# Turned scores, value products and back transposes one round later in a pipelined attention

### What does this kernel compute?

```python
scale = D ** (-0.5)                      # D = 8, H = 16
q = (query @ Wq + bq).reshape(B, Nq, H, D).transpose(0, 2, 1, 3)
k = (key_value @ Wk + bk).reshape(B, Nkv, H, D).transpose(0, 2, 1, 3)
v = (key_value @ Wv + bv).reshape(B, Nkv, H, D).transpose(0, 2, 1, 3)
attn = jnp.einsum('bhqd,bhkd->bhqk', q, k) * scale
attn = jnp.clip(attn, -CLAMP, CLAMP)
attn = jax.nn.softmax(attn, axis=-1)
...
x = jnp.einsum('bhqk,bhkd->bqhd', attn, v).reshape(B, Nq, Cq)
return x @ Wo + bo
```

### Which lines change?

One function takes the place of another for the first attention. In round t, the turned scores are now those of batches t - 2 (groups 2, 3) and t - 1 (groups 0, 1), the value products those of batch t - 3, the back transposes, normalisation and heads those of batch t - 4, the output product that of batch t - 5. The value products stand at the end of a round; the two shifts come after the first score phase and near the round's end. `outs` and `recip` have one buffer instead of two. The spread keys and queries are built from the placed copies (`ks`, `qs`) instead of the full arrays. There are 37 rounds instead of 35, and 8 instead of 4 ahead of the loop. The function has a second mode, without the clip, which isn't used here (`clamp` is true). Of the bodies, whose former text stands above, the diff below shows the new lines only.

```diff
...
-        def attend_clipped(tag, ctx, Q, K, V, sums, wo):
...
+        def attend_both_ways(tag, ctx, Q, K, V, nk, wo, dst, sums=None):
...
+            clamp = sums is not None
...
-            outs = [f32(f"outs{i}", [P, NG * P]) for i in range(2)]
-            recip = [f32(f"recip{i}", [P, H]) for i in range(2)]
+            outs = f32("outs", [P, NG * P])
+            recip = f32("recip", [P, H])
...
-            def over_rounds(eng, body):
-                for t in range(4):
-                    body(t, t)
-                with stepped(eng, 4, NB - 4, 4) as t:
+            def over_rounds(eng, body, last=NB + 5):
+                for t in range(8):
+                    body(t, t % 4)
+                with stepped(eng, 8, NB - 4, 4) as t:
                     for k in range(4):
                         body(t + k, k)
-                for t in range(NB - 4, NB + 3):
+                for t in range(NB - 4, last):
                     body(t, t % 4)
...
-                        wait(sp, s_first, b - 2)
+                            wait(sp, s_first, b - 1)
...
+                    def body(b, v):
+                        u = v % 2
+                        if has(b):
+                            if clamp:
+                                pool.wait_ge(s_place[v], (b - v) * 16 + 64)
+                            else:
+                                low_parts(b, v)
+                                pool.wait_ge(s_low, b + 1)
+                            wait(pool, s_second, b - 1)
+                            for part in range(2):
+                                i = pool.tensor_tensor(kd[u][part][:].bitcast(F32R),
+                                                       ks[v][part][:, 0:nk].unsqueeze(1).broadcast_to([P, HG, nk]),
+                                                       headsel[:].unsqueeze(2).broadcast_to([P, HG, nk]), ALU.mult)
+                            i.then_inc(s_kd, 1)
+                            wait(pool, s_first, b + 1)
+                            for part in range(2):
+                                i = pool.tensor_tensor(qd[u][part][:].bitcast(F32R),
+                                                       qs[v][part][:].unsqueeze(1).broadcast_to([P, HG, P]),
+                                                       headsel[:].unsqueeze(2).broadcast_to([P, HG, P]), ALU.mult)
+                            i.then_inc(s_qd, 1)
+                        if has(b - 2):
+                            wait(pool, s_pv, b - 3)
+                            pool.tensor_copy(vh[u][:, :, 0:8],
+                                             V[:, bass.ds(b * P - 2 * P, P)].rearrange("p (h d) -> p h d", h=H)).then_inc(s_vprep, 1)
+                    over_rounds(pool, body, NB + 2)
...
                     def body(t, v):
                         u = v % 2
+                        if has(t):
+                            pe.wait_ge(s_kd, t + 1)
+                            wait(pe, s_max, 2 * t)
+                        if has(t - 2):
+                            wait(pe, s_expB, t - 2)
+                        if has(t) or has(t - 2):
+                            score_phase(t, v, (0, 1), t - 2, (v - 2) % 4, (2, 3)).then_inc(s_first, 1)
+                        if has(t - 2):
+                            pe.wait_ge(s_inA, t - 1)
+                            pe.wait_ge(s_mrow, t - 1)
+                            shift(u, (0, 1)).then_inc(s_shA, 1)
+                        if has(t - 4):
+                            pe.wait_ge(s_outs, t - 3)
+                            for g in range(NG):
+                                i = pe.transpose(out_b[:, g * P:(g + 1) * P], outs[:, g * P:(g + 1) * P], ident[:])
+                            i.then_inc(s_back, 1)
+                        if has(t - 1):
+                            pe.wait_ge(s_mz, mz_steps * t)
+                            wait(pe, s_out, t - 5)
+                            pe.transpose(side_b[:, 0:P], mz[1 - u][:], ident[:]).then_inc(s_mt, 1)
+                        if has(t):
+                            pe.wait_ge(s_max, 2 * t + 1)
+                        if has(t - 1):
+                            pe.wait_ge(s_qd, t)
+                            wait(pe, s_expA, t - 1)
                         if has(t) or has(t - 1):
+                            score_phase(t, v, (2, 3), t - 1, (v - 1) % 4, (0, 1)).then_inc(s_second, 1)
+                        if has(t - 4):
+                            pe.wait_ge(s_heads, t - 3)
+                            pe.transpose(out_b[:, 0:P], heads[u][:], ident[:]).then_inc(s_ht, 1)
+                        if has(t - 5):
+                            pe.wait_ge(s_headT, t - 4)
+                            wait(pe, s_out, t - 5)
                             if has(t - 1):
                                 pe.wait_ge(s_mrow, t)
                             pe.matmul(side_b[:, P:P + D], headT[1 - u][:], wo[:], start=True, stop=True).then_inc(s_y, 1)
                         if has(t - 2):
+                            pe.wait_ge(s_inB, t - 1)
+                            shift(u, (2, 3)).then_inc(s_shB, 1)
+                        if has(t - 3):
+                            pe.wait_ge(s_vprep, t - 2)
+                            pe.wait_ge(s_expB, t - 2)
+                            wait(pe, s_headT, t - 3)
                             for g in range(NG):
+                                for j in range(HG):
+                                    i = pe.matmul(out_b[32 * j:32 * j + 32, g * P:(g + 1) * P], vh[1 - u][:, HG * g + j, :],
+                                                  probT[1 - u][:, g, j * P:(j + 1) * P], start=True, stop=True)
+                            i.then_inc(s_pv, 1)
                     over_rounds(pe, body)
...
                     def body(t, v):
                         u = v % 2
+                        if has(t - 2):
+                            act.wait_ge(s_shA, t - 1)
+                            wait(act, s_pv, t - 3)
+                            exps(u, 0).then_inc(s_expA, 1)
                         if has(t - 1):
+                            act.wait_ge(s_mt, t)
+                            wait(act, s_shB, t - 2)
                             for h in range(HG):
+                                i = act.activation(mrow[1 - u][:, h, :].bitcast(F32R), side_b[:, 0:P], ACT.Copy,
                                                    scale=maxsel[:, h:h + 1])
                             i.then_inc(s_mrow, 1)
+                        if has(t - 4):
+                            act.wait_ge(s_ht, t - 3)
+                            wait(act, s_y, t - 5)
+                            act.activation(headT[u][:], out_b[:, 0:P], ACT.Copy).then_inc(s_headT, 1)
+                        if has(t - 2):
+                            act.wait_ge(s_shB, t - 1)
+                            exps(u, 1).then_inc(s_expB, 1)
+                        if not clamp and has(t + 2):
+                            high_parts(t + 2, (v + 2) % 4)
+                        if has(t - 3):
+                            act.wait_ge(s_pv, t - 2)
+                            wait(act, s_back, t - 3)
+                            act.activation(outs[:], out_b[:], ACT.Copy).then_inc(s_outs, 1)
                     over_rounds(act, body)
...
                     def body(t, v):
                         u = v % 2
                         if has(t):
+                            dve.wait_ge(s_first, t + 1)
+                            row_max(t, u, 0).then_inc(s_max, 1)
+                        if has(t - 2):
+                            dve.wait_ge(s_first, t + 1)
+                            in_place(1).then_inc(s_inB, 1)
+                        if has(t - 4):
+                            dve.wait_ge(s_back, t - 3)
+                            o = out_b[:].rearrange("p (h c) -> p h c", h=H)
+                            dve.reciprocal(recip[:].unsqueeze(2), o[:, :, 8:9]).then_inc(s_recip, 1)
+                            dve.wait_ge(s_recip, t - 3)
+                            wait(dve, s_ht, t - 5)
+                            dve.tensor_tensor(heads[u][:].rearrange("p (h d) -> p h d", h=H), o[:, :, 0:8],
+                                              recip[:].unsqueeze(2).broadcast_to([P, H, 8]), ALU.mult).then_inc(s_heads, 1)
+                        if has(t):
+                            dve.wait_ge(s_second, t + 1)
+                            row_max(t, u, 1).then_inc(s_max, 1)
                         if has(t - 1):
+                            dve.wait_ge(s_second, t + 1)
+                            in_place(0).then_inc(s_inA, 1)
                         if has(t):
                             dve.wait_ge(s_max, 2 * t + 2)
                             wait(dve, s_mt, t - 1)
+                            m = negmax[u][:].rearrange("p (g r) -> p g r", g=NG)
+                            parts = mz[u][:].rearrange("p (g c) -> p g c", g=NG)
+                            if clamp:
```

(145 more changed lines are left out.)

41 lines of the change are left out of this document (3 added, 38 removed).

### What did one profiled run look like?

The page is one execution under the profiler, slowest core; times in us unless marked ns, Lnnn a source line. Parts: engine busy times, 40 slices in busy tenths (PEclk is TensorE's granted clock), DMA queues, the critical chain, the costliest instruction groups (busy, mean ns, idle before and its releaser), DMA issues. The chain is left out here.

```text
span 2287.7 us, 41367 instructions
## 1 busy us (share of the span) xinstructions
PE 1916.9 (84%) x12403; PEld 1515.3 (66%) x12434; DVE 1548.5 (68%) x3185; ACT 1029.2 (45%) x2602; POOL 1149.6 (50%) x1146
## 2 busy tenths in 40 slices
PE   4677777347999999996699999997579996389998
PEld 3445444236888888884599999997345553378886
DVE  5666666776777777777666666666556665567776
ACT  2333334123555555553466565663223442245554
POOL 4544342225666666764233333333567674176664
PEclk9666666558999999998799999999789998589999
DMA  5100000005555555541000000000000000032222
GB/s 116 43 25 28 23 28 10 5 14 138 142 144 136 136 142 142 143 129 37 4 4 3 3 3 3 3 3 1 0 1 1 0 0 1 6 94 79 79 65 69
DMA packets 99837, 114.58 MB, mean 50 GB/s; under 512 B 18432, under 2 KB 55360, under 8 KB 99744
## 3 DMA queue, kind: packets, MB, share of 16 engines
q1 hardware_dynamic: 93744, 110.89, 18.3%
q10 hardware_dynamic: 6000, 2.57, 0.5%
HBM read 101.76 MB, written 3.28 MB: 46 GB/s over the span
## 5 line engine op out<-in xcount | busy, mean ns | idle before, releaser
L76 POOL TENSOR_TENSOR b_moe_hid_low<-b_moe_hid,b_moe_hid_high 128x512 fp32r<-128x512 f32 x256 | 331.7, 1296 | 168.8 <-ACT b_moe_hid_high L1206 167.2
L1212 ACT ACTIVATE bank<-bank 128x512 f32<-128x512 f32 x384 | 223.5, 582 | 369.9 <-PE bank L83 369.8
L1746 POOL TENSOR_TENSOR c_prob<-c_prob,c_recip 128x480 f32<-128x480 f32 x128 | 126.4, 988 | 306.2 <-DVE c_recip L1897 306.2
L1855 ACT ACTIVATE c_prob<-bank,c_shift 128x120 f32<-128x120 f32 x512 | 178.0, 360 | 180.3 <-DVE c_shift L1889 180.3
L1237 DVE TENSOR_TENSOR b_moe_gu<-bank,XC 128x512 f32<-128x512 f32 x256 | 176.8, 691 | 109.4 <-PE bank L83 108.3
L76 POOL TENSOR_TENSOR e_moe_hid_low<-e_moe_hid,e_moe_hid_high 128x512 fp32r<-128x512 f32 x128 | 165.8, 1296 | 83.8 <-ACT e_moe_hid_high L1206 83.0
L71 DVE CAST c_ts_high<-bank 128x480 fp32r<-128x480 f32 x128 | 84.9, 664 | 163.5 <-PE bank L1777 163.5
L1242 DVE TENSOR_TENSOR b_moe_hid<-bank,b_moe_gu 128x512 f32<-128x512 f32 x256 | 177.0, 691 | 8.7
L1206 ACT ACTIVATE b_moe_hid_high<-b_moe_hid 128x512 fp32r<-128x512 f32 x256 | 159.7, 624 | 5.8 <-DVE b_moe_hid L1242 5.1
L613 DVE TENSOR_REDUCE a_att_negmax<-bank 128x8 f32<-128x960 f32 x64 | 74.1, 1158 | 103.8 <-PE bank L506 99.6
L1777 PE MATMUL bank<-c_cs,mT 96*128 96x120 f32 x1024 | 136.5, 277 | 7.1 <-POOL c_wvp_low L76 4.9
(11 more groups left out here) (368 smaller groups left out, 5606.6 us busy)
## 6 DMA issues: line engine op xcount, KB each, us to landing
XC<-b_comb SPq DMA_DIRECT2D x256, 256.0 KB, 4.3
XC<-e_comb SPq DMA_DIRECT2D x64, 256.0 KB, 3.1
X<-in_x SPq DMA_DIRECT2D x4, 512.0 KB, 8.8
a_att_qs_high<-XC SPq DMA_DIRECT2D x32, 64.0 KB, 1.8
a_att_qs_low<-a_Q_low SPq DMA_DIRECT2D x32, 64.0 KB, 1.9
a_att_ks_high<-a_K_high SPq DMA_DIRECT2D x32, 64.0 KB, 1.9
a_att_ks_low<-a_K_low SPq DMA_DIRECT2D x32, 64.0 KB, 1.9
b_moe_w_gate<-in_b_wgT SPq DMA_DIRECT2D x8, 256.0 KB, 2.8
```

What stands on the lines that cost most here:

```text
L76: return eng.tensor_tensor(low.bitcast(F32R), x, high, ALU.subtract)
L1212: act.activation(gate_b[j % 4][:], gate_b[j % 4][:], ACT.Silu).then_inc(s_silu, 1)
L1746: pool.tensor_tensor(prob[k][:], prob[k][:], recip[:, k, :].unsqueeze(2).broadcast_to([P, HG, NKV]), ALU.mult).then_inc(s_norm, 1)
L1855: i = act.activation(prob[k][:, h, :], score_b[g % 2][:, h * NKV:(h + 1) * NKV], ACT.Exp, bias=shift[:, k, h:h + 1], accum_out=sums[:, k, ...
```

### How fast was the old version?

| | |
|---|---|
| time, median of 3 (lowest to highest) | 2288.22 us (2273.74 to 2291.34) |
| profiled execution: its time, its span | 2289.47 us, 2287.7 us |
| busy share of the span: PE, DVE, ACT, POOL | 84%, 68%, 45%, 50% |
| slices 3 to 7 of 40 (114 to 400 us): PE busy tenths | 7, 7, 7, 7, 7 |
| the same slices: granted clock of PE in tenths | 6, 6, 6, 6, 6 |

### What was predicted before the run?

PE was taken to bound the round: 7 + 0.6 + small handovers, about 7.8 us, DVE just below at 6.5 us. 32 x (10.0 - 7.8) = 70 us less drain gave 58 us, more if the clock rises: 2224 us, range 2192 to 2258.

### What happened to the run time?

The edit saved 4.6% of the run time.

The kernel after took 2180.3 us, median of four runs (2176.52 to 2183.19), against 2288.8 us before: a ratio of 0.9538, 95% interval 0.9494 to 0.9582, or 108 us less. That is faster, as forecast, but past the fast end of the range (2192 us), and 1.7 times the 64 us that were forecast.

The account below looks back on a forecast made before the run.

Parts of the forecast that it names:

- the fast end of the range: For the whole kernel, the shortest time the prediction allowed: 2192 us, against a forecast of 2224 us.
- the term for PE's work: In a first-attention round, PE's own work besides its two waits: some 7 us of 10.0 us, kept unchanged.
- a higher clock: With shorter gaps, a higher granted clock would take the round towards DVE's bound of 6.5 us; not counted on.
- its sum: Over the first attention: 32 x (10.0 - 7.8) = 70 us saved, less draining two more rounds: 58 us.
- the drain: At the first attention's end, two more rounds of emptying the pipeline, about 6 us each.
- The second bound: DVE's work per round: two row maxima and two clips, plus about 1.5 us small work: 6.5 us.
- The two waits that the prediction counted one by one: PE waits for DVE in each old round: 1.69 us for the clipped maximum, 1.41 us for the normalised heads.
- The new wait inside the round: Before the second score phase, PE waits for the exponential (1.02 us) and first row maximum; 0.6 us left uncovered.
- The way to slower: Exponential, heads and shared output bank form a serial loop: rounds stay 10.1 us, 2310 us in all; slower given 0.02.

### Why was the prediction right in direction and wrong in size?

The change moved the turned scores and the value products of the first attention one round later, back transposes and output two, so that PE (TensorE) would no longer stand in front of two results of DVE (VectorE). The forecast was 2224 us, from rounds of 7.8 us instead of 10.0 us; measured were 2180.3 us instead of 2288.8 us, and rounds of 6.32 us.

**The main cause of the gain is the clock of PE.** Before, PE stood still in every round for 1.41 us in front of the heads and for 0.8 to 1.7 us in front of the maximum, and its granted clock was 0.66 of full speed on average: it fell to 1.2 GHz and came back to 2.4 GHz within the round. After, the waits are about 0.6 us and the clock stands at 0.98. The 32 value products show it: 1.94 us before, 1.08 us after, unchanged instructions. With nothing but small extra products put into the old waits, the old order took 2215.0 us instead of 2288.7 us at a clock of 1.00: 74 us, against 108 us for the whole change, with every wait still in place. The clip of the maximum had no part in it (919 ns in the median, 846 ns before). The Trainium skill, page "TensorE: Matmul & The Clock Gate", section "HAM oscillation — how this bites in real kernels", describes a loop whose wait puts TensorE back to half clock in every pass, so that each pass starts slow. There the wait is for a DMA and is longer; in this trace the clock falls once in every round as well, with waits of at most 1.7 us and DVE as the one that is waited for.

**The step that failed** is the term for PE's work. The prediction saw the granted clock of 0.66 and took PE's 7 us a round over as they stood. It named a higher clock as a way to shorter rounds but did not count on it: its sum gives 58 us, and the forecast of 64 us leaves 6 us for the clock. At a clock of 0.98 PE is busy for 4.9 us of a round with the same work. A duration that was measured between waits was used in a schedule that has no such waits. With 7.8 us replaced by the 6.32 us that were measured, the same sum gives 32 x 3.7 = 118 us less the drain of 3.7 us; the profiled span fell by 113 us.

**The second bound was over-sized too.** DVE was put at 6.5 us a round, as the sum of the durations of its operations; the fast end of the range, 2192 us, stands for rounds of about 6.6 us by the prediction's own sum. In the kernel after with the normalisation ahead of the second clip, DVE is busy for 98% of the time and the round is 5.7 us. Part of the excess is the clip of the maximum, 0.85 us in the median before and 0.285 us after. Another part is that the records of operations that follow each other overlap: a row maximum that starts at 203.22 us and lasts 1.16 us is followed by a clip from 204.29 us on.

**The mechanism in the order was right, but one half of it carries the other.** With small extra products in the waits the clock is steady, and the orders can be compared (clocks from 160 to 240 us):

| order | with extra products, clock 1.00 | as it is |
|---|---|---|
| as before | 2215.0 us | 2288.7 us (clock 0.66) |
| turned scores later | 2217.8 us | 2271.7 us (0.73) |
| value products and the rest later | 2184.0 us | 2194.7 us (0.87) |
| both, the change | 2174.4 us | 2180.3 us (0.98) |

The two waits that the prediction counted one by one are one stretch of DVE: second row maximum, clip of the maximum, clip of the scores, normalisation. Moving the turned scores alone only joined the two waits into one of 2.56 us. What covers the stretch is that the value products stand behind the second score phase. Taken in this sequence, the account is 74 us for the clock, 41 us for the order (31 and 10), less 6 us for rounds in which the clock still falls; the last figure is not resolved by the times. In another sequence the shares would differ, since the new order is also what lets the clock rise. And the 41 us are not the order on PE alone: the clip of the maximum fell from 919 ns in the median to 294 ns with the value products later, together with a new place of GpSimd's work, which may be up to 20 us of them (0.6 us x 32, an estimate that no run tests).

**The new wait inside the round was right in size.** The prediction left 0.6 us for the exponential in front of the second score phase; the trace has 0.5 to 0.6 us. It also had PE find other work in front of both old waits; in front of the heads 0.64 us of the 1.41 us stayed.

**The drain was over-sized.** Two more rounds were put at 12 us; the end of the stage takes 3.7 us longer (21.6 instead of 17.9 us).

**The way to slower**, a closed loop through the output bank, exists but is shorter than was feared: row maximum, clip, normalisation, turn of the heads, value products and first score phase take 6.2 us together, and not 10.1 us. Leaving out the clip in it took 28 us off the kernel, and exchanging the clip and the normalisation 17 us, to 2163.0 us.

### What carries over to other kernels?

When the granted clock of a stage is well below 1, its PE durations are not a property of the work: look for the same instructions elsewhere in the trace at the other level, and do the sum with both. Before a pipeline is rearranged, putting harmless products into the waits tells in one run how much of a loss is the clock, as long as they end before what is waited for. Two waits for results that one engine makes one behind the other can be a single wait, as here; then it is the work that can cover all of it that has to move.

### What was not expected of the hardware?

The clock is not a smooth function of the waits. In the kernel after it stays at full for several rounds with waits of 0.5 to 0.6 and 0.64 us in each, and then falls for part of a round behind waits of the same size. The round from 227.97 us on took 7.58 us instead of 6.2 us, with these products in it:

```profile
229.40 0.48 PE L523 MATMUL bank<-a_att_kd_high,a_att_qs_high 32*128 32x480 f32 x2 [0.59 <-ACT a_att_probT L597]
...
231.01 0.33 PE L573 MATMUL bank<-ident,a_att_heads 128*128 128x128 f32 x1 [0.64 <-DVE a_att_heads L673]
...
232.03 1.90 PE L589 MATMUL bank<-a_att_probT,a_att_vh 120*32 120x128 f32 x32
```

The value products run at half speed (1.90 us) after the same two waits that preceded 1.08 us elsewhere. What tells the one round from the other stays open.

And a small operation of DVE can be held up by GpSimd: the clip of the maximum, 128x16 elements, took from 293 to 1183 ns before. In the kernel before, every one of them that took over 0.3 us ended within 0.05 us of the end of a product of GpSimd, as here:

```profile
229.46 1.17 DVE L637 TENSOR_SCALAR a_att_mz<-a_att_negmax,a_att_limit 128x16 fp32r<-128x16 f32 x1
229.57 1.04 POOL L474 TENSOR_TENSOR a_att_qd_low<-a_Q_low,headsel 128x512 fp32r<-128x512 f32 x1
```

After, GpSimd is idle at that point of the round in mid-stage, and all 32 took 282 to 294 ns. No run here changed this alone, so that it is contention is read from the trace and not shown by an experiment.
